# The transposed mask of a graph attention layer: made by ScalarE in two passes instead of by VectorE in one

## What was changed

ScalarE makes the transposed mask in two passes: Square of (source number minus the partition's number) into a new buffer `apart`, then Relu of (1 minus that), which is 1 where the two are equal and 0 elsewhere. It does so for group g+1 ahead of the exponential of group g. VectorE's comparison is gone; it sets two constants once.

```diff
+        apart = ph.sb("apart", [P, 2, W * P])
+        minus = ph.sb("minus", [P, 1])
+        one = ph.sb("one", [P, 1])
...
         @block.scalar
         def _(act):
-            with act.Fori(0, NG3 // 2) as b:
-                for h in range(2):
-                    g = b * 2 + h
-                    act.wait_ge(s_z, g * 2 + 4)
-                    act.wait_ge(s_sum, g * NL + NL)
-                    nc.scalar.activation(pay[:, h, :, HEADS * DOUT:PAY], z[:, h, 1], ACT.Exp).then_inc(s_exp, 1)
+            act.sem_inc(s_hotT, 2)
+            act.wait_ge(s_set, 2)
+
+            def turned(g, b, h):
+                act.wait_ge(s_ld[h], (b + 1) * 16)
+                act.wait_ge(s_hotT, g + 1)
+                nc.scalar.activation(apart[:, h, :], rowl[:, h, :], ACT.Square, bias=minus[:]).then_inc(s_apart, 1)
+                act.wait_ge(s_apart, g + 1)
+                act.wait_ge(s_e, g + 1)
+                nc.scalar.activation(hotT[:, h].rearrange("p u f -> p (u f)"), apart[:, h, :], ACT.Relu, bias=one[:],
+                                     scale=-1.0).then_inc(s_hotT, 1)
+
+            def weights(g, h):
+                act.wait_ge(s_z, g * 2 + 4)
+                act.wait_ge(s_sum, g * NL + NL)
+                nc.scalar.activation(pay[:, h, :, HEADS * DOUT:PAY], z[:, h, 1], ACT.Exp).then_inc(s_exp, 1)
+
+            turned(0, 0, 0)
+            with act.Fori(0, LAST) as b:
+                turned(b * 2 + 1, b, 1)
+                weights(b * 2, 0)
+                turned(b * 2 + 2, b + 1, 0)
+                weights(b * 2 + 1, 1)
+            turned(NG3 - 1, LAST, 1)
+            weights(NG3 - 2, 0)
+            weights(NG3 - 1, 1)
 
         @block.vector
         def _(dve):
-            dve.sem_inc(s_hotT, 2)
+            nc.vector.tensor_scalar(minus[:], T.iota_col[:], -1.0, None, ALU.mult).then_inc(s_set, 1)
+            nc.vector.memset(one[:], 1.0).then_inc(s_set, 1)
             dve.sem_inc(s_z, 2)
             dve.sem_inc(s_pay, 8)
             dve.sem_inc(s_add, NL)
-
-            def turned(g, b, h):
-                dve.wait_ge(s_ld[h], (b + 1) * 16)
-                dve.wait_ge(s_e, g + 1)
-                nc.vector.tensor_scalar(hotT[:, h].rearrange("p u f -> p (u f)"), rowl[:, h, :], T.iota_col[:], None,
-                                        ALU.is_equal).then_inc(s_hotT, 1)
...
                 if not start:
                     adds(g - 1, blocks, (0,))
-                if not last:
-                    turned(g + 1, b * 2 + (h4 + 1) // 2, 1 - h)
                 if not start:
                     adds(g - 1, blocks, (1,))
                 payload(g, h, h4, 0)
...
-            turned(0, 0, 0)
             straight(0, 0)
```

More of the change, by code:

```diff
@@ L1994, in edge_layer3 @@
         s_tile = ph.sems("tile", 4)
-        s_hotT, s_lo, s_hot, s_e, s_z, s_exp, s_pay, s_sum, s_add, s_go = (
-            ph.sem(n) for n in ("hotT", "lo", "hot", "e", "z", "exp", "pay", "sum", "add", "go"))
+        s_set, s_apart, s_hotT, s_lo, s_hot, s_e, s_z, s_exp, s_pay, s_sum, s_add, s_go = (
+            ph.sem(n) for n in ("set", "apart", "hotT", "lo", "hot", "e", "z", "exp", "pay", "sum", "add", "go"))
         Q = NG3 // 4
```

## The computation

```python
def _L3_gnn_ref(h, W, Wl, Wr, b, edge_index):
    x = h @ W                                   # 6250 x 64
    el = x @ Wl.T                               # 6250 x 4 heads
    er = x @ Wr.T
    src, dst = (edge_index[0], edge_index[1])
    e = el[src] + er[dst]
    e = jnp.exp(jax.nn.leaky_relu(e, negative_slope=0.2))
    rowsum = jax.ops.segment_sum(e, src, num_segments=N)
    w = e / jnp.maximum(rowsum, EPS)[src]
    heads = [jax.ops.segment_sum(w[:, hd:hd + 1] * x[dst], src, num_segments=N) for hd in range(H)]
    out = jax.nn.elu(jnp.stack(heads, axis=1) + b)
    return out.reshape(N, H * x.shape[1])
```

## Baseline

| what | value |
|---|---|
| time before, median of 3 (lowest to highest) | 6654.01 us (6648.59 to 6660.29) |
| profiled execution: its own time, span of its trace | 6659.31 us, 6657.8 us |
| busy over the span: PE, DVE, ACT, POOL | 5268.2, 3531.4, 2414.0, 3878.1 us |
| the last layer's edge stage, 5400 to 5600 us: PE, DVE, ACT, POOL busy in these 200 us | 134.27, 108.38, 14.36, 156.41 us |
| gathers there (L2020): number, busy, mean, idle of the engine ahead of them | 928, 1014.0 us, 1093 ns, 290.5 us, of which "issue" 282.2 |
| comparison (L2079), DVE: number, median; who waited for it | 116, 747 ns; TensorE 450.8 us |
| payload product (L2103), straight mask (L2087), DVE, mean | 1219 ns, 1225 ns |
| exponential (L2067), ACT: number, mean; table loads ahead of it | 116, 229 ns; 58 of 1283 ns |
| gathers that started at 5815.98 and 5817.44 | 1.16 and 1.17 us |

### Profiler output for the unedited kernel

How to read it: one execution, slowest core, us unless ns; L and a number is a source line. 1 busy time by engine, 2 the same in 40 slices (tenths; PEclk the granted TensorE clock), 3 DMA queues, 4 the chain that set the end, 5 groups by cost and what they waited for, 6 DMA issues and landing times. The chain is left out here.

```text
span 6657.8 us, 100182 instructions
## 1 busy us (share of the span) xinstructions
PE 5268.2 (79%) x22447; PEld 3711.4 (56%) x22448; DVE 3531.4 (53%) x8475; ACT 2414.0 (36%) x4846; POOL 3878.1 (58%) x3760
## 2 busy tenths in 40 slices
PE   4779999999769999997999678888883666666660
PEld 2446666666438888886888433333333455555540
DVE  7468888888434444444885511111116455555547
ACT  0258888888417777775003500000001100000002
POOL 1147777777306777775000077777772677777770
PEclk8889999999759999999999755555555677777775
DMA  1667777777667767776992344444445222222252
GB/s 43 240 198 218 217 218 218 219 219 218 205 239 225 220 214 224 223 225 200 306 306 83 114 104 105 105 106 105 106 106 169 79 72 71 71 72 72 73 61 81
DMA packets 533804, 1057.11 MB, mean 159 GB/s; under 512 B 148253, under 2 KB 243329, under 8 KB 533737
## 3 DMA queue, kind: packets, MB, share of 16 engines
q0 software_dynamic: 227424, 577.31, 31.1%
q1 hardware_dynamic: 306313, 479.04, 23.5%
HBM read 793.33 MB, written 261.77 MB: 158 GB/s over the span
## 5 line engine op out<-in xcount | busy, mean ns | idle before, releaser
L2020 POOL DMA_INDIRECT e_xr<-xr_tab,e_idst x928 | 1014.0, 1093 | 290.5 <-issue 282.2
L1931 PE MATMUL e_ps_m<-e_xs,e_hot 128*128 128x256 f32 x1664 | 971.8, 692 | 207.8 <-DVE e_hot L1952 137.6
L1028 POOL DMA_INDIRECT e_kv<-kv_tab,e_isrc x832 | 877.8, 1055 | 323.9 <-issue 227.5
L1479 POOL DMA_INDIRECT msg_tab<-e_msg,e_ipos x832 | 837.6, 1007 | 310.2 <-issue 231.6
L1903 POOL DMA_INDIRECT e_xs<-hs_tab,e_isrc x832 | 806.2, 969 | 254.4 <-issue 236.9
L1931 PEld LDWEIGHTS e_ps_m<-e_xs,e_hot 128*128 128x128 f32 x1664 | 405.2, 303 | 774.0 <-issue 496.0
L1520 PE MATMUL e_ps_f<-e_w,e_hid 128*128 128x256 f32 x3328 | 802.0, 385 | 0.0
L2046 PE MATMUL e_ps_m<-e_pay,e_hot 128*128 128x260 f32 x1856 | 688.7, 549 | 6.7 <-DVE e_pay L2103 6.7
L1520 PEld LDWEIGHTS e_ps_f<-e_w,e_hid 128*128 128x128 f32 x3328 | 613.0, 193 | 69.0
L2046 PEld LDWEIGHTS e_ps_m<-e_pay,e_hot 128*128 128x128 f32 x1856 | 519.1, 287 | 133.8 <-issue 7.1
L2036 PE MATMUL e_ps_e<-el_b,e_hotT 128*128 x2784 | 195.0, 174 | 450.9 <-DVE e_hotT L2079 450.8
(11 more groups left out here) (325 smaller groups left out, 10864.0 us busy)
## 6 DMA issues: line engine op xcount, KB each, us to landing
c_mg<-msg_tab SPq DMA_DIRECT2D x116, 1032.0 KB
e_rowl<-lo_rows SPq DMA_DIRECT2D x116, 512.0 KB
e_ea<-in_ea20T_dram SPq DMA_DIRECT2D x416, 128.0 KB
e_rowd<-dstf_rows SPq DMA_DIRECT2D x104, 512.0 KB
msg_tab<-pad SPq DMA_DIRECT2D x110, 258.0 KB, 4.3
e_ea<-in_ea64T_dram SPq DMA_DIRECT2D x104, 256.0 KB
e_win<-qs_tab SPq DMA_DIRECT2D x104, 256.0 KB
e_win<-x1s_tab SPq DMA_DIRECT2D x104, 256.0 KB
```

Source lines behind the costliest of these rows:

```text
L1028: pool.indirect_dma_start(kv2[:, h % 2, u, :], None, T.kv_tab, bass.IndirectOffsetOnAxis(isrc[:, h, u:u + 1], 0)).then_inc(s_tile[h % 2][u ...
L1479: pool.indirect_dma_start(T.msg_tab, bass.IndirectOffsetOnAxis(ipos[:, h, u:u + 1], 0), msg[:, h % 2 * G + u, :], None).then_inc(s_sent[h ...
L1931: nc.tensor.matmul(ps_a[:, h % 2, 0:H], hot[:, h % 2, u, :], xs4[:, h, u, :], start=(u == 0), stop=(u == G - 1)).then_inc(s_red, 1)
L2020: pool.indirect_dma_start(xr[:, h, u, :], None, T.xr_tab, bass.IndirectOffsetOnAxis(idst[:, h, u:u + 1], 0)).then_inc(s_tile[h], 16)
```

## On the chip

The edit saved 0.62% of the run time.

The change made the kernel faster: 6613.84 us (median of 4 runs, 6608.0 to 6619.41) against 6655.7 us for the kernel before in the same comparison, a ratio of 0.9938 with a 95% interval of 0.9921 to 0.9955. The prediction was 6712 us, slower; the measured time lies near the lower end of its range, on the side that it gave a chance of 0.26.

What follows compares the result with a forecast made beforehand. GpSimd's gathers, held by running VectorE operations, were taken to set the pace of the last edge layer. Waits of 1.70 us against 1.12 add 0.58 us per group, 67 us in 116 groups, less a little: 6712 us, range 6610 to 6732.

Steps and rivals of the forecast that it cites:

- the side that it gave a chance of 0.26: Whole kernel: faster by over 0.2%, chance 0.26; within 0.2% had 0.14, slower by over 0.2% had 0.60.
- What bounds the stage: Last edge layer: 928 gathers on GpSimd set the pace, each waiting for the end of the running VectorE operation on SBUF.
- the start of the first product: VectorE, per group: second add starts at 5814.11 instead of 5814.77, first payload product at about 5814.45 instead of 5815.11.
- The wait of 1.04 us: Gather of 5814.50: asks at 5814.63, waits for the product's end at 5815.67, 1.04 us instead of 0.23.
- the forecast loss: Gathers' waits, per group: 1.70 us against 1.12 before, 0.58 us more, in 116 groups 67 us.
- the gather's request: GpSimd: a gather asks for something about 0.13 us after its start and waits if a VectorE operation on SBUF is running.
- 0.60 for slower: Whole kernel: chance of 0.60 that the change makes it slower by over 0.2%.
- The sum of the waits before: Gathers of a group in the kernel before: waits of 0.23 + 0.22 + 0.23 + 0.43, given as 1.12 us.
- The other side: If the gather asks before the product, three later ones wait about 0.5 us in all; each group gains 0.6 us: 6584 us.
- a little: Taken off the loss, as half the groups had a table load ahead of the exponential; groups keeping it change by nothing.
- ScalarE's passes: ScalarE: two passes of about 1.0 us each in a group of 11.1 us, 1.5 at most used, running ahead of the logits.

## Looking back

### Why the prediction was wrong

**The main cause of the measured outcome.** The kernel became faster because GpSimd's gathers, which set the pace of the stage, are held up less by VectorE. A gather takes 0.94 us undisturbed; what it takes beyond that is its wait for a VectorE operation that is running when it starts. Count the gathers of a group from the one whose landing starts the logits. Before, the comparison stood between VectorE's first two adds and held the third gather of nearly every group until its end; everything on VectorE behind it came later by as much, and held three more gathers. In every second group the product also had to wait for ScalarE's table load of 1.28 us. With both out of the chain from the logits to the product, the third gather runs free, and only three are held. Summed over a group without a table load, the gathers waited 0.23 + 0.22 + 0.23 + 0.43 = 1.11 us before, in one with a load 0.19 + 0.39 + 0.23 + 0.43 = 1.24; after, 0.20 + 0.23 + 0.43 = 0.86 in one group and 0.12 + 0.23 + 0.43 = 0.78 in the next. The mean difference is 0.36 us, in 115 steps 41 us; the measured medians are 41.9 us apart.

That it was the place of the comparison, not its engine, was shown by kernels that leave it on VectorE. The table has the length of the stage in one profiled execution, and the time as a ratio to the kernel before with its 95% interval.

| kernel | stage, us | ratio |
|---|---|---|
| before: comparison and table load in the chain | 1306.3 | 1 |
| table load alone moved out | 1308.9 | 0.9991 (0.9981 to 1.0001) |
| comparison alone moved behind the straight mask | 1290.6 | 0.9966 (0.9955 to 0.9978) |
| both moved, comparison still on VectorE | 1264.7 | 0.9948 (0.9931 to 0.9964) |
| the changed kernel, comparison replaced by ScalarE's two passes | 1265.3 | 0.9938 (0.9921 to 0.9955) |

Both moved give what the changed kernel gives, within the intervals, though VectorE has lost no work. Moving the comparison is what every gain needs; alone it shortened the stage by 15.7 us.

**What bounds the stage: right.** The prediction put the pace of the stage on the gathers, each held up by the VectorE operation that is running when it starts. The gathers' mean fell from 1093 to 1050 ns, the gaps between them stayed (290.5 and 290.6 us), and 928 x 43 ns is the whole gain.

**The step that failed: the start of the first product.** The prediction moved the product forward by the 0.66 us between the comparison's start and the second add's, as if the second add could follow the first after 0.34 us. That put the product 1.25 us after the start of the logits, just ahead of the third gather. But by the program each add waits for the one before it to complete, and the comparison had hidden this wait. In the changed kernel the second add started 0.67 us after the first, with 0.25 us of idle time between them put down to the first add, and the product 1.65 us after the logits began: 0.35 us behind the third gather's start. The wait of 1.04 us that made up the forecast loss did not occur; the sum of waits was 0.8 to 0.9 us instead of 1.70. The code shows this wait, and so does the trace of the kernel before, in its last group, which has no comparison: there the second add started 0.66 us after the first, with 0.23 us of idle time put down to the first, and the product 1.47 us after the logits began. Why the wait takes this long stays open: in the same groups the second operation of the logits, which waits for the first in the same way, starts 0.04 us after its end (at 5810.00, where the first runs 0.19 us from 5809.77).

**A second error, in the gather's request.** The prediction let the gather ask for what it needs about 0.13 us after its start, and so gave the product a margin of 0.18 us. The runs show that a product holds a gather if it started before the gather did: with the first add moved ahead of the logits, a product that began 0.04 us after a gather's start left it alone (0.95 us); with two idle additions ahead of the first add, one that began 0.07 us after it did so too (0.94 us), and one that began 0.07 us before it made it 1.97 us. The 0.13 us shows only at the other end, where an operation finishes: a held gather ends some 0.82 us after it, where 0.94 is a gather's whole length, and in the changed kernel one that started 0.13 us before a product's end (5584.39, with the product of 5583.30, 1.22 us) took 0.94 us. On this scale the prediction's schedule had a margin of 0.05 us, and 0.60 for slower was too sure.

**The sum of the waits before.** The prediction writes 1.12 us for 0.23 + 0.22 + 0.23 + 0.43, which is 1.11; this changes nothing.

**The mechanism behind the forecast loss: right, in another kernel.** With the first add moved ahead of the logits, the product started before the third gather, held it (1.78 us) and cost 0.79% against the changed kernel, which made the kernel slower than before (ratio 1.0017, 1.0008 to 1.0027). Shifting the product the other way gave a cost that goes up and down: with two idle additions, whose results nothing uses, ahead of the first add the ratio to before was 1.0012 (1.0002 to 1.0021), with four it was 0.9972 (0.9959 to 0.9984).

**The other side, as the prediction told it: right in kind, too large.** It said that if the gather asks first each group gains 0.6 us, 6584 us. The gather did go first; the gain was 0.36 us, as three gathers waited 0.8 to 0.9 us and not 0.5: the product, and all behind it, started 0.4 us later than in that schedule. It rested this case on a margin of 0.1 to 0.2 us between gather and product, not on the adds' wait, which it left out; that the gather went first for this other reason was luck for that case.

**The table load: nothing alone, but worth something with the comparison gone.** The prediction took off "a little" for it and said that groups in which it stays ahead of the exponential change by nothing. The compiler did not keep it there: in the changed kernel it stands ahead of the Square. What the prediction said of groups that keep it is borne out by other kernels. The kernel before with the load taken out of the exponential's way, and nothing else, took 0.9991 of its time (0.9981 to 1.0001): the comparison kept the product back anyway. With the comparison already late and the load still there, the fourth gather of a group with a load waited 0.63 us instead of 0.39, which used up what the third had gained. Taking the load out as well shortened the stage by another 25.9 us in the traces, more than the 15.7 us of the comparison alone; the medians' ratio went from 0.9966 to 0.9948, with intervals that overlap, so the size of this share is not settled. In the changed kernel the load stands ahead of the Square; what part of its gain hangs on that was not measured by itself.

**ScalarE's passes: harmless, as forecast, though longer.** The prediction had ScalarE's two new passes at about 1.0 us each, in time that it has to spare. They took 1.15 us each; with the table load that is at most 3.6 us of a group's 11, ahead of the logits.

The Trainium skill (SBUF — State Buffer, SBUF: two separate sides) calls the port that VectorE and GpSimd share an exclusive lock that whoever starts first holds for its whole instruction. For the payload products these runs agree, down to the 0.07 us on either side of a gather's start. For the comparison they do not: one that started 0.37 us after a gather still ran its 0.75 us, and the gather took 1.24 us (lines below).

### What to carry to other kernels

Where GpSimd's gathers set the pace, look at each VectorE operation that holds them by its start and end against the gathers' starts, not by its length alone: one that ran where no gather starts cost nothing here, and a shorter VectorE chain cost 0.8% here, when the product came ahead of a gather. Before moving the operations behind a removed one forward, read in the code what each of them waits for, as a removed operation may have hidden a wait for completion (0.25 us here), and look for a group at the edge of the loop that already runs without the operation. When two things stand side by side in a chain, as the comparison and the table load did, removing one alone can show little or nothing of what both are worth together (here 0.9991 and 0.9966 alone, 0.9948 together). Moving an operation to its own engine's idle time can bring as much as moving it to another engine (0.9948 against 0.9938, with overlapping intervals).

### What the runs showed of the hardware

- An indirect gather of one tile takes 0.94 us undisturbed. One that starts during a VectorE operation with two SBUF operands (1.22 us) or during the comparison of f32 to bf16 (0.75 us) ends about 0.82 us after that operation: at 5815.67 with a comparison that ended at 5814.86, at 5825.78 with a product that ended at 5824.96. For a product it goes by which started first, within 0.07 us.
- The comparison also lengthens a gather that had started before it. In the kernel before with the early table load alone, this gather took 1.24 us:

```profile
6394.85 1.24 POOL L2021 DMA_INDIRECT e_xr<-xr_tab,e_idst  x1 [0.30 <-issue]
...
6395.22 0.75 DVE L2081 TENSOR_SCALAR e_hotT<-e_rowl,iota_col 128x1024 bf16<-128x1024 f32 x1
```

  It ends 0.12 us after the comparison. The Trainium skill (SBUF — State Buffer, A bandwidth-pool intuition that's wrong) gives "blocked until DVE-end + ~115 ns" for a DMA issued by GpSimd beside a copy on VectorE; this gather agrees.
- An add with one operand in PSUM doesn't hold a gather. With two idle additions, the gather of 5822.56 started during them and took 0.94 us:

```profile
5822.07 0.76 DVE L2134 TENSOR_TENSOR e_idle<-acc,e_ps_m 128x260 f32<-128x260 f32 x2 [0.21 <-issue]
...
5822.56 0.94 POOL L2024 DMA_INDIRECT e_xr<-xr_tab,e_idst  x1 [0.30 <-issue]
```

- Two adds, of which the second waits for the first by a semaphore, start 0.67 us apart (5810.41 and 5811.08 in the changed kernel). An operation that need not wait for the add ahead of it starts 0.34 us after it (5811.42 after 5811.08).
- Square, Relu and Exp together needed one table load in two groups (46 loads of 1283 ns for 92 exponentials), as the exponential alone had needed before (58 for 116).
